# Loading and splitting the last eight features earlier in a float32 matmul kernel, with the head weights read from another layout

**Profiler page.** The page is one execution under the profiler, slowest core; times in us unless marked ns, Lnnn a source line. Parts: engine busy times, 40 slices in busy tenths (PEclk is TensorE's granted clock), DMA queues, the critical chain, the costliest instruction groups (busy, mean ns, idle before and its releaser), DMA issues.

```text
span 408.2 us, 4646 instructions
## 1 busy us (share of the span) xinstructions
PE 398.5 (98%) x1764; PEld 322.6 (79%) x1764; DVE 349.1 (86%) x331; ACT 191.4 (47%) x182; POOL 12.7 (3%) x32
## 2 busy tenths in 40 slices
PE   8999799999999999999999999999999999999995
PEld 5778688888888888888888888888888888888851
DVE  3999999899999999999984889999888755996335
ACT  4465644644474444444444854444444457444200
POOL 1000009000000000000000000000000000000000
PEclk9999999999999999999999999999999999999998
DMA  7999788987666777676506799876676777771000
GB/s 232 400 397 399 275 257 233 346 287 266 235 245 232 254 259 251 210 253 232 213 4 255 243 361 332 323 274 246 254 259 206 245 228 222 237 220 60 2 0 0
DMA packets 30182, 96.39 MB, mean 236 GB/s; under 512 B 3752, under 2 KB 9648, under 8 KB 24912
## 3 DMA queue, kind: packets, MB, share of 16 engines
q1 hardware_dynamic: 29536, 95.44, 67.7%
q0 software_dynamic: 624, 0.66, 0.8%
HBM read 96.08 MB, written 0.00 MB: 235 GB/s over the span
## 4 chain that ended last, share of the span: by engine, by line
PE 87%; DVE 7%; issue 2%; DMA 1%; ACT 1%; SPq 0%; DVEq 0%
PE sums L555 85%; DVE xs L417 2%; DMA open_x<-x_p 1%; DVE x_lo_home L394 1%; DVE x_lo_early L394 1%; ACT x_hi L315 1%; DVE ws L407 1%; PE sums L617 1%; PE sums L661 1%; DVE w_lo L389 1%; DVE x_lo_home L443 1%; DVE ws L421 0%; DVE c_early L536 0%; DVE c_early L540 0%; ACT x_hi L304 0%
## 5 line engine op out<-in xcount | busy, mean ns | idle before, releaser
L555 PE MATMUL sums<-x_hi,w_hi 128*128 128x512 f32 x560 | 175.0, 392 | 1.5 <-ACT x_hi L298 0.9
L555 PE MATMUL sums<-x_hi,w_lo 128*128 128x512 f32 x560 | 174.0, 391 | 0.0
L555 PEld LDWEIGHTS sums<-x_hi,w_hi 128*128 128x128 f32 x560 | 105.2, 189 | 26.2 <-ACT x_hi L315 1.4
L329 ACT ACTIVATE x_hi<-xs 128x2048 fp32r<-128x2048 f32 x64 | 122.1, 1908 | 3.9 <-DVE xs L434 3.0
L555 PEld LDWEIGHTS sums<-x_hi,w_lo 128*128 128x128 f32 x560 | 105.7, 189 | 22.2
L555 PE MATMUL sums<-x_lo_home,w_hi 128*128 128x512 f32 x384 | 119.1, 390 | 2.2 <-DVE x_lo_home L443 2.2
L324 ACT ACTIVATE w_hi<-ws 128x512 fp32r<-128x512 f32 x64 | 40.6, 635 | 169.4 <-PE sums L555 165.7
L443 DVE TENSOR_TENSOR x_lo_home<-xs,x_hi 128x2048 fp32r<-128x2048 f32 x44 | 100.6, 2287 | 6.7 <-ACT x_hi L329 6.6
L555 PEld LDWEIGHTS sums<-x_lo_home,w_hi 128*128 128x128 f32 x384 | 72.2, 188 | 17.7 <-issue 2.6
L440 DVE TENSOR_TENSOR w_lo<-ws,w_hi 128x512 fp32r<-128x512 f32 x64 | 43.9, 686 | 11.4 <-ACT w_hi L324 11.4
L427 DVE TENSOR_TENSOR xs<-xs 128x2048 f32<-128x2048 f32 x20 | 45.7, 2283 | 0.0
(11 more groups left out here) (74 smaller groups left out, 150.7 us busy)
## 6 DMA issues: line engine op xcount, KB each, us to landing
xs<-x_p SPq DMA_DIRECT2D x40, 1024.0 KB, 5.6
xs<-x_p SPq DMA_DIRECT2D x57, 512.0 KB, 6.7
ws<-w_p SPq DMA_DIRECT2D x57, 256.0 KB, 3.5
ws<-w_p SPq DMA_DIRECT2D x43, 128.0 KB, 4.6
open_x<-x_p SPq DMA_DIRECT2D x2, 512.0 KB, 6.6
stm_all<-stm SPq DMA_DIRECT2D x1, 1024.0 KB, 8.3
open_x<-x_p SPq DMA_DIRECT2D x2, 256.0 KB, 4.0
open_w<-w_p SPq DMA_DIRECT2D x3, 128.0 KB, 4.4
```

The source lines that it names most:

```text
L329: nc.scalar.activation(x_hi[:, g % HI, :, :], x_pair(g), ACT.Copy).then_inc(x_hi_ready, 1)
L555: return nc.tensor.matmul(sums[:, bank, :], w[:, m * P:(m + 1) * P], x[:, c * BANK:(c + 1) * BANK], start=start, stop=stop, skip_group_che ...
```

**Starting point.**

| What | Value |
|---|---|
| Median of 3 runs | 410.19 us |
| Profiled execution, its own time | 409.96 us |
| Its span | 408.2 us |
| Granted TensorE clock over the span, share of full | 0.997 |
| TensorE busy | 398.5 us (98%) |
| VectorE busy | 349.1 us (86%) |
| ScalarE busy | 191.4 us (47%) |
| GpSimd busy | 12.7 us (3%) |
| DMA, mean | 236 GB/s |

**Task.**

```python
# features (1024, 2, 5128), stm (1024, 2, 1), W_ft (512, 5128), W1 (32, 1024), W2 (1, 32)
w = jnp.einsum('bpf,mf->bpm', features, W_ft) + b_ft
accumulator = stm * w
l1_x = jnp.clip(accumulator, 0.0, 1.0).reshape(features.shape[0], -1)
l2_x = jnp.clip(l1_x @ W1.T + b1, 0.0, 1.0)
return l2_x @ W2.T + b2
```

**Change tried.** The wait of GpSimd ahead of the memsets and loads of the last eight features goes from nine steps done to three (`STAGED`). ScalarE rounds these features ahead of step 10 instead of 15; VectorE's four small subtractions on them move from steps 13, 15, 16 and 17 to 8, 12, 14 and 16. The head weights `w1_t` stay (1024, 32) in DRAM and are brought into the same tile by a strided load, in pieces of 32 elements (128 B).

```diff
-    L1 = w1_t.shape[2]
+    L1 = w1_t.shape[1]
...
-            pool.wait_ge(step_done, 9)
+            pool.wait_ge(step_done, STAGED)
             pool.memset(xr_raw[:, :], 0.0).then_inc(rest_zeroed, 1)
             pool.memset(wr_raw[:, :, :], 0.0).then_inc(rest_zeroed, 1)
...
-            pool.dma_start(w1_sb[:, :, :], w1_t).then_inc(head_loaded, 16)
+            pool.dma_start(w1_sb[:, :, :], w1_t.rearrange("(k p) o -> p k o", p=P)).then_inc(head_loaded, 16)
...
-                if g == 15:
+                if g == 10:
                     sc.wait_ge(rest_loaded, 16 * 8)
                     nc.scalar.activation(xr[:, :], xr_raw[:, :], ACT.Copy).then_inc(rest_hi, 1)
...
-                if g == 13:
+                if g == 8:
                     dve.wait_ge(rest_loaded, 16 * 8)
...
                 low_step(g)
-                if g in (15, 16):
-                    q = 32 if g == 15 else 96
+                if g in (12, 14):
+                    q = 32 if g == 12 else 96
                     dve.wait_ge(rest_hi, 1)
...
-                if g == 17:
+                if g == 16:
                     dve.wait_ge(rest_hi, 2)
...
-        "w1_t": np.ascontiguousarray(arr["L0_rec_W1"].T.reshape(-1, 128, 32).transpose(1, 0, 2)),
+        "w1_t": np.ascontiguousarray(arr["L0_rec_W1"].T),
```

**Outcome.** Run time went up by 0.61%.

The changed kernel took 412.53 us (median of 16 runs, 410.22 to 415.02); the kernel before, measured beside it, took 410.02 us (median of 16 runs, 15 of them from 409.26 to 411.77 and one of 673.56). The ratio is 1.0061, with a 95% interval of 1.0039 to 1.0084: slower by 2.5 us, where no change was forecast. The profiled execution took 413.34 us with a span of 411.6 us, 3.4 us more than the span before.

The account below looks back on a forecast made before the run. The prediction took TensorE to bound the kernel where the change acts. With no work removed, the moved pieces fitting and the 2.2 us wait staying, 0 us saved and 0 us added gave 410.2 us, range 409.3 to 411.4.

Parts of the forecast that it names:

- TensorE bounds the kernel and waits for VectorE only once, 2.2 us at step 6: From about 28 us TensorE streams matmuls, 5.44 us a step against VectorE's 4.6; between opening and 130 us, one 2.2 us wait.
- the eight loads would be there near 40 us: GpSimd's eight early loads issue until about 32 us, land near 40 us; VectorE asks for them at about 50.6 us.
- the moved rounding and subtractions fit into room that was there: Step 8: 1.9 us room for 0.4; ScalarE's two 1 us copies: 2.86 us gap; after steps 12, 14: some 5 us.
- the single 2.2 us wait comes before all of them and stays: TensorE's wait for VectorE at step 6 precedes the moved pieces and stays 2.2 us.
- the sum of 0 us added: Whole kernel: 0 us saved and 0 us added, so 410.2 us.
- The chance of 0.94 for no change: Forecast chance that the kernel's time stays the same, beside 0.02 for faster and 0.04 for slower.
- The way to the other side: Eight loads and 1,024 small pieces meet opening loads; landing after 52 us, VectorE then TensorE wait; with 4 us, 414 us.

**Why the prediction was wrong.**

The main cause of the loss is that the eight small loads, each into 16 partitions, halve the rate of all DMA transfers while they run, and that the change put them where the big loads had no rate to give. The changed kernel took 412.53 us beside 410.02. The busy DMA engines moved 210 and 201 GB/s from 32 to 40 us instead of 397 and 400. The x of step 7 landed 17.6 us after its issue instead of 11.6, VectorE stood idle 1.78 us for it, and TensorE's only wait grew from 2.2 to 4.1 us. With the same bytes sent into all 128 partitions in one load, at the same time and from the same engine, the rate was 400 GB/s from 32 to 34 us, while its packets ran, and the kernel took 410.11 us beside 411.15 for the kernel before. That load is also one instead of eight and reads 128 different rows instead of the same 16 again, so which of the three matters is not separated. With only the start of GpSimd's loads moved, and no computation, the kernel took 412.38 us beside 411.15; with the head's loads put back late and the eight still early, 411.90. With the eight loads made twice, the rate stayed at 191 to 206 GB/s for 16 us and the kernel took 415.57 us beside 410.72.

Point by point, the forecast was 410.2 us, range 409.3 to 411.4, and no change.

- That TensorE bounds the kernel and waits for VectorE only once, 2.2 us at step 6, was right for the kernel before.
- That the eight loads would be there near 40 us, well ahead of their first use, was right: in the changed kernel the last of them landed by about 40 us, and VectorE uses them at 52.26 us with no idle time in front.
- That the moved rounding and subtractions fit into room that was there was right. With all of them moved, and the eight loads issued behind the big loads of step 8, the kernel took 411.07 us beside 411.15.
- That "the single 2.2 us wait comes before all of them and stays", and so the sum of 0 us added, was the step that failed. The wait does come before every moved piece of computation, but not before the moved loads: they start at 28 us, the wait is at 42. The loads were followed to their own landing only; what they did to the others in the same engines was put at 0 us without a reason. It measured 2.5 us between the medians, and 3.4 us between the two profiled spans. The chance of 0.94 for no change rested on this.
- The way to the other side that was named saw that the loads meet an opening at 400 GB/s, but took the eight loads for the ones that would be late. It was the big loads, and the loss came at step 6, not at step 8.

The sum for the two profiled executions comes from the timelines of TensorE. Step 6 begins at 41.37 instead of 41.65 us (-0.28); its wait is 4.09 instead of 2.18 (+1.91); the next five pairs of matmuls take 3.96 us instead of 2.39, at a granted clock of 0.55 to 0.60 (+1.57). That is 3.20 of the 3.4 us by which the span grew. So in this pair nearly half of the loss is the clock, which falls to its lower level behind the wait. A kernel with its loads untouched and 1.7 us of extra work on VectorE at the same place shows the same two parts without any early load: a wait of 3.9 us, a clock of 0.50 from 46 to 52 us, and 413.96 us beside 410.72.

The fall of the clock is no fixed price. Of 19 executions of the changed kernel with a recorded clock, the three with a clock of 1.00 over the span took 410.22 to 410.97 us, at most 1 us more than the kernel before, and the sixteen at 0.988 to 0.996 took 412.14 to 415.02. The kernel before has two groups as well: of 31 executions, 15 took 409.33 to 410.39 us and 16 took 411.15 to 411.91, with clocks of 0.994 to 1.00 and 0.988 to 0.996. Its median therefore shifts by about 1 us (410.02, 410.72 and 411.15 in three measurements) with how many fall in each group. One execution with GpSimd's loads early and no computation moved had the clock at 0.50 from 46 to 48 us behind a wait of only 2.2 us, the wait behind which the profiled execution of the kernel before kept 1.00. What was behind a particular fall, beyond that a wait preceded it, the runs don't show.

On why loads of this form are slow, the Trainium skill, page "SBUF — State Buffer", section "Door 1: The DMA port swizzle", has a rule: the rate depends on how many of the 16 ports the target partitions reach, and partitions 0 to 15 reach four, for about 109 GB/s. The traces agree with that rule in direction: with the eight loads in the queue of the big ones the rate was 137 GB/s over 4 us and 127 over the first two of them, and with both queues running 201 to 210; with all partitions written it was 400. That the ports are the reason was not measured by itself.

The Trainium skill, page "DMA: Bandwidth & Descriptors", section "Issuing engines are not separate DMA queues", says that transfers of all issuing engines run on the same 16 engines and interleave. The trace agrees: with one load into all partitions issued by GpSimd, the two queues had 51.4% and 50.7% of the engines from 32 to 34 us.

**What to carry to other kernels.**

Before a transfer is moved to another time, look at what the DMA engines do there (share and GB/s together) and which load lands with the least room; the price of a small load is the engine time that it takes from the others, not its bytes. This could be read before the change: where the kernel made the same loads later, the engines were fully busy at 192 GB/s instead of 400. Give a load that is early and not urgent a place behind the urgent ones in their own queue, or the form that kept the full rate here, one load into all partitions; and count for a longer TensorE wait the slower clock behind it as well, which in the profiled execution brought 1.6 us on top of 1.9.

**What the runs showed of the hardware.**

- Eight loads of 64 KB into 16 partitions each kept all transfers at 201 to 210 GB/s for 8 us beside the big loads, though they are 0.5 MB; the same bytes in one load into 128 partitions ran at 400 GB/s. Twice as many kept the total at 191 to 206 GB/s for 16 us.
- Put behind big loads in one queue, with the second queue silent, the fall was deeper: 137 GB/s from 38 to 42 us.
- A TensorE wait of 3.9 us was followed by about 6 us at the lower clock level in the kernel with the VectorE delay, one of 4.1 us by about 3.5 us in the changed kernel; after 2.2 us it fell in one of the four executions with a trace and kept 1.00 in the other three.
